# Keys' rotary features in three fp32r products, exponentials in a ring of three pairs of heads, and a plan set anew

### What does this kernel compute?

```python
kv_c = x @ W_kv
kv_c = kv_c * rsqrt(mean(kv_c * kv_c, -1) + EPS) * g_kv
q_c = x @ W_q
k_content, v = heads(kv_c @ W_kdec, 8), heads(kv_c @ W_vdec, 8)
q_content = heads(q_c @ W_qdec, 8)
k_rope = rotary(heads(x @ W_krope, 32))      # y * cos + rotated(y) * sin
q_rope = rotary(heads(q_c @ W_qrope, 32))
q, k = concat([q_content, q_rope]), concat([k_content, k_rope])
attn = softmax(causal(q @ k.T / sqrt(40)))
x = layernorm(x + merge(attn @ v) @ W_o)
shared = silu(x @ shared_gate_w.T) * (x @ shared_up_w.T) @ shared_down_w.T
idx, w, _ = route(x, router_w, correction_bias)   # 4 of 16 experts, from 2 of 4 groups
h = silu(x @ gate_w) * (x @ up_w)                 # of every expert, 32 wide
out = layernorm(x + shared + sum over experts of (h * weight) @ down_w)
```

### What was edited?

The keys' weights and the turned input are each split into a high and a low part in fp32r, and the product becomes three of fp32r: high by high, low by high, high by low. The exponentials are kept in a ring of three pairs of heads (fifteen tiles). The maxima run 25 steps ahead in place of 23, and several tasks change their steps. The expert matrices are split later, on VectorE alone, in three parts each, where ScalarE made the high half. In the last chunk the rows of maxima are placed from SyncE's queue. The buffers of the experts lie over all fifteen tiles, and their first loads there wait for the last `pv`.

```diff
...
 SB = PS * PAIRS
+PAIR_RING = 3
 MAX_BANKS = (0, 1, 6)
-AHEAD = 23
+AHEAD = 25
 LAST = SB * B
...
-BLOCK_AT = (-49, (-47, -43), (-38, -35), (-28, -26), (-17, -15))
-MOVE_AT = (-50, -43, -31, -13, -10)
-READ_AT = (-35, -38, -18, -15)
-ROUTE_AT = (71, 71, 73, 74, 77, 79)
+BLOCK_AT = (-49, (-47, -44), (-38, -37), (-28, -26), (-17, -15))
+MOVE_AT = (-50, -45, -29, -11, -10)
+READ_AT = (-36, -38, -18, -15)
+ROUTE_AT = (71, 71, 71, 73, 77, 79)
 ROUTES = len(ROUTE_AT)
...
         put(s - 57, "kv_high", c)
-        put(s - 57, "kv_low", c)
+        put(s - 55, "kv_low", c)
         put(s - 51, "kv_turn", c)
-        put(s - 53, "latents", c)
+        put(s - 52, "latents", c)
         put(s - 30, "values", c)
...
         for g in range(GROUPS):
-            put(s + 2 * PS * (g + 1) + 0 - AHEAD, "split_maxima", c, g)
+            put(s + 2 * PS * (g + 1) + 1 - AHEAD, "split_maxima", c, g)
             put(s + 2 * PS * g - ROWS_LEAD, "rows", c, g)
...
             put(s + 2 * PS * g + TURN_LAG, "turn", c, g)
-        put(s + 33, "load_residual", c)
+        put(s + 35, "load_residual", c)
         put(s + 48, "turn_heads", c)
...
         put(s + 51, "norm", c)
-        put(s + 54, "x1", c)
-        put(s + 67, "turn_x1", c)
+        put(s + 52, "x1", c)
+        put(s + 68, "turn_x1", c)
         put(s + 70, "logits", c)
...
     put(s + 3, "picks", c)
-    put(s + 6, "matrices_high", c)
-    put(s + 8, "matrices_low", c)
-    put(s + 10, "picks_high", c)
-    put(s + 12, "first_split", c)
+    put(s + 19, "matrices", c)
+    put(s + 22, "picks_high", c)
+    put(s + 24, "first_split", c)
     for m in range(LAST):
...
-        wkr = sb("wkr", [P, 2, BLOCKS, BH, 2, RH])
+        wkr_hi = sb("wkr_hi", [P, 2, BLOCKS, BH, 2, RH], f32r)
+        wkr_lo = sb("wkr_lo", [P, 2, BLOCKS, BH, 2, RH], f32r)
         wqr_hi = sb("wqr_hi", [P, 2, BLOCKS, BH, 2, RH], f32r)
...
         xt = sb("xt", [P, T])
+        xt_hi = sb("xt_hi", [P, T], f32r)
+        xt_lo = sb("xt_lo", [P, T], f32r)
         q2 = sb("q2", [P, T], f32r)
...
         va = sb("va", [P, 2, NT, NH * VW + SLOT - VW])
-        probs = sb("probs", [P, 2, 2 * PS, T])
+        probs = sb("probs", [P, PAIR_RING, PS, T])
         nm = sb("nm", [P, 2, NT, HG])
...
         s_read2 = sem("both_scratch_read")
+        s_xth = sem("x_turned_high")
         s_qh = sem("query_latents_high")
...
-        arena, taken = probs[:, 1, :, :].rearrange("p s t -> p (s t)"), [0]
+        arena, taken = raw, [0]
...
-        arena, taken = probs[:, 0, :, :].rearrange("p s t -> p (s t)"), [0]
         xd = [view(NT * C).rearrange("p (n d) -> p n d", n=NT) for _ in range(2)]
...
                                                      tile[i * RD:i * RD + RD, use % 2, :, :].bitcast(f32)).then_inc(s_mv[use % 2], 16)
+                    elif kind == "place" and c == B - 1:
+                        after(sp, s_mh, GROUPS * c + u + 1)
+                        for n in range(2):
+                            s = slot(c, HG * u)
+                            sp.dma_start(qs[STACK_ROWS + n:STACK_ROWS + n + 1, s:s + HG, :].bitcast(f32),
+                                         rows[HG * n:HG * n + HG, :].bitcast(f32)).then_inc(s_row[u], 16)
                     elif kind == "load_matrices":
...
-            sp.wait_ge(s_pv, GROUPS * B - 1)
+            sp.wait_ge(s_pv, GROUPS * B)
             sp.wait_ge(s_kept, 16 * (B - 1))
...
                         pool.tensor_tensor(out=tick[:, 1:2], in0=mhalf[:, 0:1], in1=mhalf[:, 0:1], op=ALU.add)
-                        at = probs[:, (u // 2) % 2, :, :]
-                        s = PS * (u % 2)
-                        for part in (at[:, s:s + 4, 0:P], at[:, s + 1:s + 4:2, 3 * P:4 * P],
-                                     at[:, s + 4, :].rearrange("p (a c) -> p a c", a=2)[:, :, 0:P]):
+                        at = probs[:, (PAIRS * c + u) % PAIR_RING, :, :]
+                        for part in (at[:, 0:4, 0:P], at[:, 1:4:2, 3 * P:4 * P],
+                                     at[:, 4, :].rearrange("p (a c) -> p a c", a=2)[:, :, 0:P]):
                             pool.affine_select(out=part, in_=part, compare_op=ALU.is_ge, fill=0.0, base=0,
...
             act.wait_ge(s_w, 16 * LOADS)
-            for b in range(SH):
-                act.activation(wqr_hi[:, 0, 2 * b:2 * b + 2, :, :, :].rearrange("p k h d f -> p k h (d f)"),
-                               wqr_raw[:, b, :, :, :, :].rearrange("p k h d f -> p k h (d f)"), ACT.Copy).then_inc(s_prepared[0], 1)
-                for d in range(2):
-                    act.activation(wqr_hi[:, 1, 2 * b:2 * b + 2, :, d, :], wqr_raw[:, b, :, :, 1 - d, :],
-                                   ACT.Copy).then_inc(s_prepared[0], 1)
+            for w_high, w_raw in ((wkr_hi, wkr_raw), (wqr_hi, wqr_raw)):
+                for b in range(SH):
+                    act.activation(w_high[:, 0, 2 * b:2 * b + 2, :, :, :].rearrange("p k h d f -> p k h (d f)"),
+                                   w_raw[:, b, :, :, :, :].rearrange("p k h d f -> p k h (d f)"), ACT.Copy).then_inc(s_prepared[0], 1)
+                    for d in range(2):
+                        act.activation(w_high[:, 1, 2 * b:2 * b + 2, :, d, :], w_raw[:, b, :, :, 1 - d, :],
+                                       ACT.Copy).then_inc(s_prepared[0], 1)
             act.activation(wqd_hi[:, :, :], wqd_raw.rearrange("c (h e) -> c e h", h=NH), ACT.Copy).then_inc(s_prepared[0], 1)
...
                         after(act, s_made[n], made)
-                        act.activation(xt[:, :], bank, ACT.Copy).then_inc(s_read[n], 1)
+                        act.activation(xt[:, :], bank, ACT.Copy)
+                        act.activation(xt_hi[:, :], bank, ACT.Copy).then_inc(s_xth, 1)
                     elif kind == "latents":
...
                         m = PS * u + k
-                        if m % (2 * PS) == 0:
-                            after(act, s_pv, GROUPS * c + u // 2 - 1)
+                        if k == 0:
+                            after(act, s_pv, (PAIRS * c + u - PAIR_RING) // 2 + 1)
                         after(act, s_st, SB * c + m + 1)
-                        act.activation(probs[:, (u // 2) % 2, PS * (u % 2) + k, :], psum[:, 4 + m % 2, :], ACT.Exp,
+                        act.activation(probs[:, (PAIRS * c + u) % PAIR_RING, k, :], psum[:, 4 + m % 2, :], ACT.Exp,
                                        scale=SCALE).then_inc(s_exp, 1)
...
                                           ).then_inc(s_stk[t], 16)
-                    elif kind == "place":
+                    elif kind == "place" and c < B - 1:
                         after(act, s_mh, GROUPS * c + u + 1)
...
                         act.activation(ot[:, :], psum[:, 7, :], ACT.Copy).then_inc(s_oc, 1)
-                    elif kind == "matrices_high":
-                        act.wait_ge(s_we, 16 * 4)
-                        act.activation(w_hi, w_in, ACT.Copy).then_inc(s_wh, 1)
-                    elif kind == "picks_high":
-                        act.wait_ge(s_pick, 3)
-                        act.wait_ge(s_clear, 1)
-                        for row in (0, LOW):
-                            act.activation(picks_r[row:row + E, :], picks, ACT.Copy).then_inc(s_wh, 1)
-                    elif kind == "first_split":
-                        for half in range(2):
-                            act.wait_ge(s_mv[half], moved(NB * B - 2 + (NB * B + half) % 2))
-                        act.wait_ge(s_dxt[0], 32)
-                        act.activation(x_hi[0], xdt[0], ACT.Copy).then_inc(s_xh, 1)
                     elif kind == "turn_heads":
...
             dve.tensor_scalar(wkv_raw, wkv_raw, gkv[:, 0:1], None, ALU.mult).then_inc(s_prepared[1], 1)
-            for d in range(2):
+            for n, (w_low, w_high, w_raw, end) in enumerate(((wkr_lo, wkr_hi, wkr_raw, P), (wqr_lo, wqr_hi, wqr_raw, QR))):
+                dve.wait_ge(s_prepared[0], 6 + 7 * n)
                 for b in range(SH):
-                    dve.tensor_copy(wkr[:, 1, 2 * b:2 * b + 2, :, d, :], wkr_raw[:, b, :, :, 1 - d, :]).then_inc(s_prepared[1], 1)
-            for b in range(SH):
-                dve.tensor_copy(wkr[:, 0, 2 * b:2 * b + 2, :, :, :].rearrange("p k h d f -> p k h (d f)"),
-                                wkr_raw[:, b, :, :, :, :].rearrange("p k h d f -> p k h (d f)")).then_inc(s_prepared[1], 1)
-            dve.wait_ge(s_prepared[0], 7)
-            for b in range(SH):
-                dve.tensor_tensor(wqr_lo[0:QR, 0, 2 * b:2 * b + 2, :, :, :].rearrange("p k h d f -> p k h (d f)"),
-                                  wqr_raw[0:QR, b, :, :, :, :].rearrange("p k h d f -> p k h (d f)"),
-                                  wqr_hi[0:QR, 0, 2 * b:2 * b + 2, :, :, :].rearrange("p k h d f -> p k h (d f)").bitcast(f32),
-                                  ALU.subtract).then_inc(s_prepared[1], 1)
-                for d in range(2):
```

(60 more changed lines are left out.)

### What did one profiled run look like?

How to read it: one execution, slowest core, us unless ns; L and a number is a source line. 1 busy time by engine, 2 the same in 40 slices (tenths; PEclk the granted TensorE clock), 3 DMA queues, 4 the chain that set the end, 5 groups by cost and what they waited for, 6 DMA issues and landing times.

```text
span 1304.1 us, 23143 instructions
## 1 busy us (share of the span) xinstructions
PE 1166.7 (89%) x7608; PEld 832.5 (64%) x7608; DVE 1018.0 (78%) x2649; ACT 710.8 (55%) x1251; POOL 709.5 (54%) x882
## 2 busy tenths in 40 slices
PE   3578999999999999999989989999998878999996
PEld 2246666666666666666666666666666456887885
DVE  5277779888888889898888888888878448777776
ACT  2125665656555555666555655556556554555553
POOL 4435565555646455555546564645554345677674
PEclk9789999999999999999999999999999889999999
DMA  2668777786767686777867776768763111122111
GB/s 62 161 176 180 181 165 193 166 196 179 161 183 167 177 183 177 172 188 167 192 164 188 183 159 174 168 167 181 183 160 102 35 46 44 51 59 68 52 52 49
DMA packets 111943, 186.17 MB, mean 143 GB/s; under 512 B 24432, under 2 KB 66768, under 8 KB 108752
## 3 DMA queue, kind: packets, MB, share of 16 engines
q1 hardware_dynamic: 106192, 158.47, 50.4%
q10 hardware_dynamic: 5632, 26.22, 8.1%
HBM read 44.63 MB, written 38.27 MB: 64 GB/s over the span
## 4 chain that ended last, share of the span: by engine, by line
PE 49%; DVE 27%; SPq 6%; issue 5%; ACT 5%; DMA 5%; POOL 3%; ACTq 1%; DVEq 0%; POOLq 0%
PE psum L1205 7%; DVE turned L894 6%; PE psum L1166 6%; SPq L501 5%; DVE nm L913 5%; PE psum L1188 5%; PE psum L1149 5%; DMA qs<-low 4%; PE psum L1243 3%; PE psum L1241 3%; PE psum L1242 3%; PE psum L1145 2%; DVE nm L908 2%; PE psum L1170 2%; ACT high L721 2%
## 5 line engine op out<-in xcount | busy, mean ns | idle before, releaser
L727 ACT ACTIVATE probs<-psum 128x512 f32<-128x512 f32 x640 | 373.5, 595 | 240.4 <-PE psum L1188 169.4
L913 DVE TENSOR_REDUCE nm<-psum 128x1 f32<-128x512 f32 (+2 forms) x768 | 354.4, 504 | 51.2 <-PE psum L1170 49.6
L1188 PE MATMUL psum<-qs,ks 122*128 122x512 f32 (+3 forms) x1024 | 325.6, 380 | 9.1 <-ACT probs L727 8.8
L598 POOL TENSOR_TENSOR turned<-turned 128x512 f32<-128x512 f32 x128 | 163.5, 1277 | 298.9 <-DVE turned L894 298.6
L1166 PE MATMUL psum<-ks,qs 120*128 120x512 f32 (+3 forms) x1024 | 275.1, 331 | 42.3 <-DVE nm L913 25.4
L1166 PEld LDWEIGHTS psum<-ks,qs 120*128 120x128 f32 x1024 | 184.2, 192 | 77.3 <-DVE nm L913 34.5
L894 DVE TENSOR_TENSOR turned<-psum,table 128x1024 f32<-128x1024 f32 x128 | 156.5, 1223 | 78.7 <-PE psum L1149 30.7
L1188 PEld LDWEIGHTS psum<-qs,ks 122*128 122x128 f32 x1024 | 172.6, 194 | 51.5 <-issue 32.7
L603 POOL TENSOR_TENSOR low<-turned,high 128x1024 fp32r<-128x1024 f32 x64 | 151.8, 2373 | 90.9 <-ACT high L721 90.9
L641 POOL TENSOR_TENSOR qs<-probs,ks 128x512 fp32r<-128x512 f32 x96 | 123.9, 1290 | 93.2 <-ACT ks L811 91.6
L614 POOL TENSOR_SCALAR_AFFINE_SELECT probs<-probs 128x256 f32<-128x256 f32 (+1 forms) x384 | 173.3, 483 | 0.0
(11 more groups left out here) (177 smaller groups left out, 1835.5 us busy)
## 6 DMA issues: line engine op xcount, KB each, us to landing
ks<-high SPq DMA_DIRECT2D x256, 128.0 KB, 2.6
qs<-high SPq DMA_DIRECT2D x256, 128.0 KB, 3.7
content_rows<-high SPq DMA_DIRECT2D x64, 256.0 KB, 2.8
ks<-low SPq DMA_DIRECT2D x128, 128.0 KB, 5.1
qs<-low SPq DMA_DIRECT2D x128, 128.0 KB, 3.7
qs<-content_rows ACTq DMA_DIRECT2D x64, 192.0 KB
ks<-content_rows ACTq DMA_DIRECT2D x64, 192.0 KB
content_rows<-low SPq DMA_DIRECT2D x32, 256.0 KB, 3.3
```

What stands on the lines that cost most here:

```text
L598: pool.tensor_tensor(out=turned[:, k, 0, :], in0=turned[:, k, 0, :], in1=turned[:, k, 1, :], op=ALU.add).then_inc(s_rot, 1)
L727: act.activation(probs[:, (u // 2) % 2, PS * (u % 2) + k, :], psum[:, 4 + m % 2, :], ACT.Exp, scale=SCALE).then_inc(s_exp, 1)
L913: a = dve.tensor_reduce(nm[:, g % 2, qt, h:h + 1], psum[:, MAX_BANKS[(SB * c + m) % 3], c0:c0 + (qt + 1) * P], AX.X, ALU.max, negate=True)
L1188: a = pe.matmul(psum[:, 4 + m % 2, c0:c0 + w], ks[0:STACK_ROWS + 2, s, kt * P:kt * P + P], qs[0:STACK_ROWS + 2, s, kt * P:T], start=True, ...
```

### How fast was the old version?

| what | value |
|---|---|
| time, median of 3 | 1302.92 us (1301.08 to 1307.14) |
| the profiled execution's own time, its span | 1305.98 us, 1304.1 us |
| granted TensorE clock, mean | 0.978 |
| busy: PE, DVE, ACT, POOL | 1166.7, 1018.0, 710.8, 709.5 us |
| chain that ended last | PE 49%, DVE 27%, SPq 6%, issue 5%, ACT 5%, DMA 5%, POOL 3% |
| TensorE waiting for `probs` (line 727) from 930 to 1060 us | 5.0 us, 8 times |

### What did the forecast say?

TensorE was taken to bind first, busy 187.67 of 200 us, with VectorE on about a quarter of the chain. The terms -13 + 2.5 + 2.7 - 2 = -9.8 us gave 1293 us, range 1279 to 1305.

### Faster or slower?

Slower: a run takes 3.4% more time than it did.

The changed kernel takes 1351.72 us (median of 6, 1342.35 to 1359.97) against 1303.74 us (median of 6, 1300.67 to 1310.13) for the kernel before: ratio 1.0344, interval 1.0307 to 1.0381. It is slower by 48 us. The profiled execution is the longest of the six, 1359.97 us with a span of 1358.2 us.

The account below looks back on a forecast made before the run.

Parts of the forecast that it names:

- the strongest way to the other side is the plan: Rows' transfers get 10 steps, not 12; if TensorE waits 1.5 us per chunk, 24 us return: 1317 us; slower chance 0.11.
- a pass costs 0.255 us, so six save 0.225 us of a pair: 14.4 us less on TensorE: Keys' products: six fp32r passes take 1.53 us against 1.755 us for the fp32 pair; 64 pairs save 14.4 us.
- of the 14.4 us I take 13 as arriving: Whole kernel: 13 us of TensorE's 14.4 us saving reaches the end, as waits run through VectorE for a quarter.
- 2.7 us at the start: Kernel's start: six more weight copies add about 1.5 us and the split in the first chain about 1.2 us.
- the split in the first chain: At the start, splitting the turned input lengthens the first chain by about 1.2 us.
- 2.5 us for the subtraction: VectorE's added 512-column PSUM subtraction: 0.6 us a chunk, 9.8 us over sixteen chunks, 2.5 us counted.
- the matrices' split is worth 2 us: Last chunk: the split leaves ScalarE, where exponentials are waited for, saving about 2 us.
- the ring costs nothing: Attention: the ring of three pairs is free, as a group's weighted values precede the third score step behind them on TensorE.

### Why was the prediction wrong?

**The main cause.** The plan set anew costs most of the time. Put alone into the kernel before, it took 1350.08 us against 1305.21 us, 44.9 us more; with the old plan put back into the changed kernel, the time fell by 28.2 us, to 1323.56 us. Its largest part is one number. The third part of the routing, 1.6 us of small operations on VectorE, was moved from step 73 to 71 and so ahead of the low part of the contents (the features that are not rotary), whose reading frees the two banks that TensorE fills with the keys' first products. TensorE's wait there grew from 0.84 to 2.27 us in 13 of the 16 chunks. Moved so alone in the kernel before, this number costs 27.5 us (1332.74 us); put back alone in the changed kernel, it returns 17.3 us (1334.42 against 1351.72 us).

**The step that failed: "the strongest way to the other side is the plan", with nothing for it in the sum.** The forecast looked at the plan for one effect only, the transfers of the second half's rows, and gave the other side 1317 us and a chance of 0.11. It put the other moved steps at nothing without a reason, and didn't go through the order of tasks on VectorE that they make. The list of steps shows it: a chunk has 40 steps, so the contents of the chunk three further on, at step -49 of their own, stand at step 120 - 49 = 71, and their low part at 72, between the routing's old step and its new one. The wait for the transfers did grow in the changed kernel, from 8.5 to 12.9 us between 200 and 800 us, by 0.4 us a chunk and not by 1.5; but with the plan alone in the kernel before it was 6.7 us. So the effect that was feared of the plan is not seen, and that the forecast named the plan as the danger was luck: it feared another effect of it.

**The step "a pass costs 0.255 us, so six save 0.225 us of a pair: 14.4 us less on TensorE".** The size was right while the clock was full: in the changed kernel six passes take 1.5 us from 534.64 to 536.12 us of the trace. With three products and the old plan, the six chunks of 13 without a fall of the clock took 60.0 us on average, 4.8 us of it idle time of TensorE, where the kernel before took 60.1 us with 3.7 us of idle time: without the idle time it is 1.1 us less a chunk, for the 0.9 us that were forecast. The Trainium skill, page "FP8 and Floating Point Precision", section "TensorE Precision Notes", says that true fp32 goes through the array in four passes. The trace agrees: a pair of fp32 products takes 1.755 us, eight passes of 0.22.

**The step "of the 14.4 us I take 13 as arriving".** None arrived. With the plan before, three fp32r products took 1323.56 us, and one fp32 product in their place, with all else the same, 1309.63 us: instead of 13 us saved, 14 us lost. Two things took the saving. First, idle time: VectorE's maxima set the pace behind the keys' second products, TensorE came there sooner and waited about 1.8 us in most chunks where it had waited 1.27, and so a chunk without a fall was no shorter (60.0 against 60.1 us). Second, the granted clock: it fell to 1.2 GHz behind some of these waits for 3.4 us, and behind three waits of 1.9 to 2.5 us for the transfers of the rows for 6.8 and 10.2 us. Chunks with 3.4 us at the low clock took 60.4 to 60.7 us, the one with 6.8 us 63.6, and those with 10.2 us 64.6 and 64.9. The mean clock from 200 to 800 us was 0.97 in place of 1.00. That the three products make the waits for the transfers so long is not shown: from 200 to 800 us they came to 10.4 us with them and 11.5 us with the fp32 product. The forecast has no term for the clock, which stood at 1.00 in the stretch that it read; that is the second omission.

**The step "2.7 us at the start".** The first exponential starts 3.9 us later (98.2 against 94.3 us). Six copies of the keys' weights stand ahead of the queries' from 17.01 to 18.42 us, so 1.4 us of the 1.5 that were forecast for them. The other term, the split in the first chain, was put at 1.2 us and took 2.2. From ScalarE's copy of the turned input to its copy of the first product made of it, 4.8 us pass in place of 2.6, because the bank of the turned input is freed by VectorE's subtraction now, at 22.77 us, and that stands behind the subtractions of all weights. Before it TensorE waits for 6.24 us, where it had waited 2.77 us for ScalarE's copy.

**The steps "2.5 us for the subtraction", "the matrices' split is worth 2 us", "the ring costs nothing".** The ring, the later split and the added copies and subtraction together cost 5 us (1309.63 against 1304.3 us for the kernel before on the same chip), where these terms with the 2.7 us of the start made 3.2. ScalarE's idle time before the exponentials is put down to the score products (221.0 us) and to its own issue (65.6 us), none of it to the weighted values that free the ring. The 2 us were to come from exponentials that TensorE waits for in the last chunk. With the later split, and the plan and the product as before, these waits stay at 5.0 us in eight places in the 130 us around the last exponential, as they were; in the changed kernel they are 4.0 us in six. So at most 1 us of the 2 is seen, and TensorE's waits for GpSimd's masking of the same tiles grew from 1.8 to 3.8 us there. From the last exponential's start to the end the changed kernel took 268.7 us in place of 266.7.

**What stays open.** Of the 44.9 us of the plan, 17.4 us are not in the one number. The traces show small waits for them (TensorE for the rotary products' banks 7.2 us in place of 2.3 from 200 to 800 us, for the bank that the queries' latents leave 3.6 us where there was none), but no run moved those tasks alone, nor the fourth part of the routing, which went from step 74 to 73. And what the clock's falls cost by themselves is seen in traces only. In the changed kernel the seven chunks with one fall took 63.6 us and the four without 62.5, so about 1 us goes with a fall; with the wait before the keys' products filled by small products, none fell, and the exponentials took 971 us in place of 991, in the shortest of four executions against the longest of six. The median of the four, 1345.53 us, is not told apart from 1351.72 us.

### What carries over to other kernels?

When a plan of steps is changed, list the tasks of each in-order engine in the new order, and look for a release (a bank read, a tile copied) that now stands behind work that nobody waits for. A saving on the busiest engine is worth nothing where another engine sets the pace just behind it: read which wait ends last in that place, not the busy shares of the stretch. And on TensorE a longer wait can be paid twice: in this kernel ten of 13 waits of 2.27 us had a fall of the clock behind them.

### What did the runs show of the hardware?

The granted clock fell to 1.2 GHz behind single waits of 1.8 to 2.5 us in the middle of dense work (2.27 us before the keys' products, 1.83 us before a score product), and also behind two waits of 0.73 and 0.95 us that lay 1.8 us apart; in the kernel before, single waits of 0.84 and 1.27 us at these places left it at 2.4 GHz. It did not fall behind each of them: of the 13 waits of 2.27 us in the changed kernel three have none, and of 11 such pairs of shorter waits, with the routing's third part put back, four. A fall in the middle of the attention lasted 3.4 us mostly and 10.2 us at most, and passes of 512 columns then started 0.43 us apart in place of 0.23. The Trainium skill, page "TensorE: Matmul & The Clock Gate", section "A second HAM failure mode: psum-queue depth-cycling", tells of a kernel whose short idle times between groups of products made the clock go down and up again and again; the trace of the changed kernel agrees, with 2.27 us between groups and a fall behind ten of 13.
